# Attention scores in bursts of four heads, beside expert tiles and beside logits

**Profile.** The page is one execution under the profiler, slowest core; times in us unless marked ns, Lnnn a source line. Parts: engine busy times, 40 slices in busy tenths (PEclk is TensorE's granted clock), DMA queues, the critical chain, the costliest instruction groups (busy, mean ns, idle before and its releaser), DMA issues.

```text
span 319.4 us, 5521 instructions
## 1 busy us (share of the span) xinstructions
PE 298.2 (93%) x1711; PEld 195.0 (61%) x1711; DVE 218.1 (68%) x465; ACT 167.3 (52%) x250; POOL 193.8 (61%) x212
## 2 busy tenths in 40 slices
PE   7777999998999999999999999999899999999983
PEld 2466887976877777777777777777333333333332
DVE  3888877865866667766766686666468898884144
ACT  0677975802443222324432223342998978878950
POOL 4278790069996666698557765435547888886000
PEclk9999999869999999999999999999999999999999
DMA  7799999533446444443443444411699999999323
GB/s 221 259 399 336 358 292 411 228 88 110 133 132 196 134 132 132 134 132 134 132 131 131 134 160 140 131 59 47 192 314 263 145 197 203 152 210 197 71 98 133
DMA packets 29404, 57.51 MB, mean 180 GB/s; under 512 B 4928, under 2 KB 5056, under 8 KB 29248
## 3 DMA queue, kind: packets, MB, share of 16 engines
q1 hardware_dynamic: 19264, 37.49, 32.8%
q0 software_dynamic: 7728, 18.62, 27.7%
q10 hardware_dynamic: 2384, 1.04, 1.2%
HBM read 38.52 MB, written 18.61 MB: 179 GB/s over the span
## 4 chain that ended last, share of the span: by engine, by line
PE 70%; DVE 10%; POOL 8%; issue 4%; ACT 3%; ACTq 2%; DVEq 0%; POOLq 0%
PE ps_l L1200 28%; PE ps_o L1140 7%; PE ps_l L1057 7%; PE ps_l L1129 6%; PE ps_r L1111 5%; PE ps_l L1178 5%; DVE row_max L913 4%; POOL row_in L515 4%; PE ps_r L1087 3%; PE ps_r L1148 2%; PE ps_l L1042 2%; POOL row_mid L531 2%; ACT probs L704 2%; PE ps_r L1099 2%; POOL lay L349 1%
## 5 line engine op out<-in xcount | busy, mean ns | idle before, releaser
L1200 PE MATMUL ps_l<-w_split,t_hi 128*128 x312 | 100.1, 402 | 1.1 <-ACT t_hi L656 1.1
L913 DVE TENSOR_REDUCE row_max<-ps_r 128x1 f32<-128x512 f32 x128 | 82.3, 683 | 10.7 <-PE ps_r L1111 10.6
L661 ACT ACTIVATE row_mid<-row_mid 128x512 f32<-128x512 f32 x39 | 24.6, 632 | 102.1 <-DVE row_mid L934 102.1
L531 POOL TENSOR_TENSOR row_mid<-row_mid,bias_o 128x512 f32<-128x512 f32 x39 | 50.9, 1304 | 44.0 <-ACT row_mid L661 43.8
L704 ACT ACTIVATE probs<-ps_l 128x1024 f32<-128x1024 f32 x64 | 64.2, 1031 | 11.2 <-PE ps_l L1129 10.9
L1200 PEld LDWEIGHTS ps_l<-w_split,t_hi 128*128 128x128 f32 x312 | 55.7, 188 | 11.5 <-issue 1.6
L1200 PE MATMUL ps_l<-w_split,t_lo 128*128 x156 | 61.1, 392 | 0.0
L564 POOL DMA_INDIRECT acc<-expert_rows,slots_i x32 | 49.8, 1556 | 17.3 <-issue 8.8
L934 DVE TENSOR_TENSOR row_mid<-ps_l,bias_e 128x512 f32<-128x512 f32 x39 | 27.0, 692 | 41.5 <-PE ps_l L1200 41.5
L515 POOL DMA_INDIRECT row_in<-xn_rows,gather_i x39 | 40.7, 1044 | 23.8 <-DVE gather_i L878 17.5
L1111 PE MATMUL ps_r<-k_t,q_t 32*128 32x512 f32 x128 | 41.0, 491 | 0.6 <-DVE row_max L913 0.5
(11 more groups left out here) (169 smaller groups left out, 407.1 us busy)
## 6 DMA issues: line engine op xcount, KB each, us to landing
expert_rows<-row_mid SPq DMA_DIRECT2D x39, 256.0 KB, 2.0
w_split<-in_L_ffn_W_e_dram SPq DMA_DIRECT2D x8, 512.0 KB, 6.4
xn_rows<-row_mid SPq DMA_DIRECT2D x16, 256.0 KB, 6.6
w_split<-in_L_ffn_W_e_dram SPq DMA_DIRECT2D x4, 1024.0 KB, 9.5
acc<-in_L_attn_x_dram SPq DMA_DIRECT2D x16, 256.0 KB, 5.4
out_dram<-res SPq DMA_DIRECT2D x16, 256.0 KB, 3.0
row_in<-in_L_attn_x_dram SPq DMA_DIRECT2D x8, 256.0 KB, 5.5
w_split<-in_L_attn_x_dram SPq DMA_DIRECT2D x8, 256.0 KB, 9.5
```

Of the source, the lines that this page charges most:

```text
L531: pool.tensor_tensor(row_mid[:, n % 4, :], row_mid[:, n % 4, :], bias_o[:], ALU.add).then_inc(y_done, 1)
L913: dve.tensor_reduce(row_max[:, b % 2, h, i:i + 1], ring_bank(item), AX.X, ALU.max).then_inc(freed_by_dve, 1)
L1200: mm = pe.matmul(ps_y[:, n % 2, :], a[:, n % 2, ks], rhs, start=(k == 0), stop=(k == 3 * KC - 1))
```

**Timings so far.**

| what | before |
|---|---|
| median of 3 runs (lowest to highest) | 321.46 us (320.15 to 325.24) |
| profiled execution, its own time | 321.12 us |
| its span | 319.4 us, granted clock 0.987 |
| busy PE / DVE / ACT / POOL | 298.2 / 218.1 / 167.3 / 193.8 us |
| scores (L1111) | 128 matmuls, mean 491 ns, first at 98.0 us, last at 287.4 us |
| maxima (L913) | 128 reductions, mean 683 ns |
| PE busy of each 10 us, 100 to 220 us | 10.00 |
| DVE busy of each 10 us, 100 to 220 us | 5.58 to 7.56 |
| PE busy of each 10 us, 240 to 290 us | 9.33, 9.63, 9.42, 9.35, 9.71 |
| DVE busy of each 10 us, 240 to 290 us | 9.02, 9.01, 8.57, 8.78, 8.55 |
| chain that ended last, by engine | PE 70%, DVE 10%, POOL 8%, issue 4%, ACT 3% |

**Computes.**

```python
def _L0_attn_ref(x, ...):
    qk = (x @ Wqk_w.T + Wqk_b).reshape(b, n, H, E, 2)
    q = jnp.transpose(qk[..., 0], (0, 2, 1, 3))
    k = jnp.transpose(qk[..., 1], (0, 2, 1, 3))
    ...
    scores = jnp.einsum('bhqd,bhkd->bhqk', q, k)
    attn = jax.nn.softmax(scores, axis=-1) / HEAD_DIM ** 0.5
    out = jnp.einsum('bhsl,bhlv->bhsv', attn, v)
    ...
def _L0_ffn_ref(x, ...):
    _, top_idx = jax.lax.top_k(x @ W_gate + b_gate, TOP_K)
    y_all = jax.nn.relu(jnp.einsum('bsd,edh->bseh', x, W_e) + b_e)
    return jnp.take_along_axis(y_all, top_idx[..., None], axis=2).mean(axis=2)
...
xn = _layernorm(x)
x = x + _L0_attn_ref(xn, ...) + _L0_ffn_ref(xn, ...)
```

**Patch.** Behind every second expert tile go four scores, one for each head of a group, instead of two behind each; their maxima stay at two per tile. During the expert tiles ps_o is a fourth bank of the ring. Jobs of two parts move to the tiles between bursts. In attention, 64 scores are spread over 48 halves instead of 46, and each is chosen so that its head shares no 32-row group with the logits or another score of its half. VectorE's division of the outputs is one instruction for four tiles (two in the tail) instead of one per tile.

```diff
-FIRST_HALF, HALVES = 2, 46
+FIRST_HALF, HALVES = 2, 48
...
-                    (1, 0): [("max", 2, 0)], (2, 0): [("max", 2, 1)], (2, 5): [("max", 3, 0)], (3, 1): [("max", 3, 1)]}.get((b, u), [])
+                    (1, 0): [("max", 2, 0)], (2, 0): [("max", 2, 1)], (2, 5): [("max", 3, 0)], (3, 2): [("max", 3, 1)]}.get((b, u), [])
...
-            return {2: [("k", 0, 0), ("k", 0, 1)], 5: [("q", 0, 0), ("q", 0, 1)], 15: [("max", 0, 0)], 18: [("k", 1, 0)], 19: [("k", 1, 1)],
-                    20: [("q", 1, 0)], 21: [("q", 1, 1)], 23: [("max", 0, 1)], 31: [("max", 1, 0)], 33: [("k", 2, 0)], 34: [("k", 2, 1)],
-                    35: [("q", 2, 0)], 36: [("q", 2, 1)]}.get(n, [])
+            return {2: [("k", 0, 0), ("k", 0, 1)], 5: [("q", 0, 0), ("q", 0, 1)], 15: [("max", 0, 0)], 19: [("k", 1, 0), ("k", 1, 1)],
+                    21: [("q", 1, 0), ("q", 1, 1)], 23: [("max", 0, 1)], 31: [("max", 1, 0)], 33: [("k", 2, 0), ("k", 2, 1)],
+                    35: [("q", 2, 0), ("q", 2, 1)]}.get(n, [])
+
+        def batch_scores(b, first, count):
+
+            return [("score", b, HG * (a // (HG * QT)) + a % HG, a // HG % QT) for a in range(first, first + count)]
...
-                if 0 <= n - SCORES_AT[b] < H * QT // 2:
-                    at = [2 * (n - SCORES_AT[b]) + k for k in range(2)]
-                    return [("score", b, HG * (a // (HG * QT)) + a % HG, a // HG % QT) for a in at]
+                k = n - SCORES_AT[b]
+                if 0 <= k < H * QT // 2 and k % 2 == 0:
+                    return batch_scores(b, 2 * k, HG)
             return []
 
+        def tile_maxima(n):
+
+            for b in range(2):
+                k = n - SCORES_AT[b]
+                if 0 <= k < H * QT // 2:
+                    return batch_scores(b, 2 * k, 2)
+            return []
+
         def spread_scores():
 
             halves = [[] for t in range(2 * 2 * HG * B)]
-            groups = [(b, g) for b in range(2, B) for g in range(G)]
-            left = {bg: [(i, j) for i in range(QT) for j in range(HG)] for bg in groups}
+            left = [("score", b, g * HG + j, i) for b in range(2, B) for g in range(G) for i in range(QT) for j in range(HG)]
             for k in range(HALVES):
                 t = FIRST_HALF + k
                 for n in range(2 * H * QT * k // HALVES, 2 * H * QT * (k + 1) // HALVES):
-                    b, g = groups[n // (HG * QT)]
-                    beside = [ij for ij in left[b, g] if (ij[1] < HG // 2) == (t % 2 == 1)]
-                    i, j = (beside or left[b, g])[0]
-                    left[b, g].remove((i, j))
-                    halves[t].append(("score", b, g * HG + j, i))
+                    taken = [item[2] % HG for item in halves[t]] + [2 * (t % 2), 2 * (t % 2) + 1]
+                    item = [item for item in left if item[2] % HG not in taken][0]
+                    left.remove(item)
+                    halves[t].append(item)
             return halves
...
-        ring_no = {item: n for n, item in enumerate(ring)}
+        in_tiles = sum(len(tile_scores(n) + tile_jobs(n)) for n in range(NS))
+        in_bank = {item: n % (RING + 1) if n < in_tiles else (n - in_tiles) % RING for n, item in enumerate(ring)}
+        user_before = {item: [other for other in ring[:n] if in_bank[other] == in_bank[item]][-1:] for n, item in enumerate(ring)}
...
-            return ps_r[:, ring_no[item] % RING, :]
+            return ps_r[:, in_bank[item], :] if in_bank[item] < RING else ps_o[:]
...
-                for i in range(QT - 1):
-                    dve.tensor_tensor(exact[:, i], sums[:, i, :, 0:HE], o_inv[:, i, :].unsqueeze(2).to_broadcast([P, HG, HE]), ALU.mult).then_inc(dve_step, 1)
-                    steps[0] += 1
-                i = QT - 1
-                dve.tensor_tensor(exact[:, i], sums[:, i, :, 0:HE], o_inv[:, i, :].unsqueeze(2).to_broadcast([P, HG, HE]), ALU.mult).then_inc(freed_by_dve, 1)
-                dve.wait_ge(dve_step, steps[0])
+                dve.tensor_tensor(exact, sums[:, :, :, 0:HE], o_inv[:].unsqueeze(3).to_broadcast([P, QT, HG, HE]), ALU.mult).then_inc(freed_by_dve, 1)
...
-                if kt == 0 and n > 0:
+                if n == 0:
+                    wait_kept(pe, [item for item in ring if in_bank[item] == RING][-1])
+                elif kt == 0:
                     pe.wait_ge(o_kept, 2 * b + g)
```

More of the change, by code:

```diff
@@ L299, in wait_bank @@
         def wait_bank(eng, item):
-            if ring_no[item] >= RING:
-                wait_kept(eng, ring[ring_no[item] - RING])
+            for other in user_before[item]:
+                wait_kept(eng, other)
         def wait_filled(eng, job):
@@ L937, in _ @@
                         late_low(NW + 2 + n)
-                    for item in tile_scores(n - 1):
+                    for item in tile_maxima(n - 1):
                         maximum(item)
-                        for g in range(G):
-                            if item == group_scores[item[1], g][-1]:
-                                lay_max(item[1], g)
+                        if item == group_scores[item[1], item[2] // HG][-1]:
+                            lay_max(item[1], item[2] // HG)
             def lay_o(b, g):
@@ L1001, in lay_half @@
                 link(dve.reciprocal(o_inv[:, ts], sums[:, ts, :, HE]))
[L1002 to L1005, removed]
+                link(dve.tensor_tensor(exact[:, ts], sums[:, ts, :, 0:HE], o_inv[:, ts].unsqueeze(3).to_broadcast([P, QT // 2, HG, HE]), ALU.mult))
                 link(dve.tensor_copy(o_tok[:, ts, cs].bitcast(F32R), o_exact[:, ts, cs]))
```

**Effect.** Run time went down by 3.0%.

The changed kernel takes 312.19 us (median of 4 runs, 310.9 to 313.77) against 321.29 us for the kernel before: a ratio of 0.9704, 95% interval 0.9659 to 0.9748. The predicted time was 312.6 us.

The account below looks back on a forecast made before the run. The prediction took TensorE as the bound beside the expert tiles. From 321.5 us it subtracted 6.9 us for sixteen pairs and 2.0 us for attention, giving 312.6 us, range 309 to 317.

Parts of the forecast that it names:

- TensorE bounds that stretch: Beside the expert tiles: TensorE is busy 10.00 of every 10 us from 100 to 220 us, so work removed there shortens the kernel one for one.
- A burst costs what a pair costs: Beside the expert tiles: four scores on four row groups hold TensorE as long as two, 0.43 us.
- The price of a pair: Beside the expert tiles: each pair holds TensorE 0.43 us; sixteen pairs go, saving 6.9 us.
- No wait for banks in the expert tiles: Expert tiles: last two maxima begin some 2.0 us after a tile's product, TensorE needs about 3.2 us, so no wait.
- Attention's 2 us: Attention: unshared rows and fewer VectorE multiplies win 2 us in all, part of the gain becoming waiting.
- scores that share rows with the logits: Attention: shared rows stretch two scores from 0.43 to 0.69 us, 0.26 us each; about six such pieces, 1.6 us.
- the joined divisions: Attention: VectorE loses three small multiplies per head group, 0.39 us in the chain, seven times.

**Why the prediction was right in its sum and not in all its steps.**

The time, 312.19 us, came out within 0.5 us of the forecast of 312.6 us, because one term was too small and another arrived only in part. That the two errors nearly cancelled is luck. Below, entry is attention from its first logits to the third set of products with the values, and middle is from there to the last two sets.

**Main cause: sixteen interruptions of the expert products are gone.** Shown. With the bursts divided into pairs again, and all else of the change kept, the kernel took 320.24 us (0.9925 of before), and the stretch from the first score to the first logits 124.90 us, as before (125.01); with bursts it is 115.97 us. With attention's part of the change taken back and the bursts kept, the kernel took 315.17 us (0.9769). TensorE bounds that stretch, as forecast: it was busy for 10.00 of every 10 us from 100 to 220 us before, and from 100 to 210 us in the changed kernel.

**A burst costs what a pair costs: right.** The pair held TensorE for 0.43 us, the burst of four for 0.44. Four scores on four row groups start within 0.01 us of each other. The Trainium skill, TensorEngine Tiling (Array Packing), Key Properties, says that different tiles can load weights and multiply in parallel; the trace agrees.

**The price of a pair: too small.** The forecast took 16 x 0.43 = 6.9 us, from the pair's start to the start of the next transposes. The stretch between the products of two tiles is 0.58 us without a pair and 1.16 us with one, so a pair costs 0.58 us: 0.09 are lost entering it and 0.06 leaving it. 16 x 0.58 = 9.3 us; the traces show 9.04. Both stretches stood in the trace of before, and the right reading was their difference, with the transition on either side. The same section of that page says that a change of tiling mode drains the engine. That would fit the 0.15 us; no run here isolates it.

**No wait for banks in the expert tiles: right.** All sixteen bursts take the same 1.16 to 1.17 us between the products of two tiles. The fourth bank and the moved jobs, with pairs, changed the stretch by 0.1 us.

**One of the sixteen became a wait: missed.** At the last tile VectorE's own work from bias to bias (two maxima, the laying out of maxima, the next bias) takes 3.63 us. With the pair TensorE took nearly that long, 3.42 us; without it, it takes 2.72 and waits, and the second logits come 1.87 us after the first instead of 1.18. Of 9.04 us, 0.69 are given back there.

**Attention's 2 us: about right in the middle, wrong in one of its two reasons, mostly lost at the entry.** The middle of attention won 2.42 us, and the whole change without its bursts 2.4 us. But the forecast put 1.6 us of it down to scores that share rows with the logits, reading a burst stretched from 0.43 to 0.69 us as such a case. The plan of the kernel before has only two halves of 46 that share rows, and this burst is in neither: its scores use the first two row groups, its logits the last two. The stretch was a wait for a bank. Timeline of the kernel before, all engines: the earlier score in the bank that the stretched burst needs, its maximum (the second of two, with the result after it), and the burst's loads of weights:

```profile
256.93 0.50 PE L1111 MATMUL ps_r<-k_t,q_t 32*128 32x512 f32 x1
256.95 1.28 DVE L913 TENSOR_REDUCE row_max<-ps_r 128x1 f32<-128x512 f32 x2
...
258.02 0.44 PEld L1111 LDWEIGHTS ps_r<-k_t,q_t 32*128 32x128 f32 x2
258.19 0.69 DVE L974 TENSOR_TENSOR res<-ps_r,acc 128x512 f32<-128x512 f32 x1
```

The ring has three banks, so the burst's second score takes the bank of the score of 256.93 us, three users back. That one's maximum ends at 258.23, and the second load of weights (0.18 us long, ending at 258.46) starts at 258.28; the products with the values follow 0.43 us behind that, at 258.71. The changed kernel, in which no half shares rows, still has such bursts:

```profile
225.09 0.69 DVE L925 TENSOR_REDUCE row_max<-ps_r 128x1 f32<-128x512 f32 x1 [0.76 <-issue]
...
225.53 0.79 PE L1114 MATMUL ps_r<-k_t,q_t 32*128 32x512 f32 x2
```

Here the maximum ends at 225.78, and the products with the values start at 226.26, 0.73 us behind the burst's start. What did win there: with the old spread alone put back the middle took 73.00 us, with the divisions single as well 74.13, against 71.93 for the whole change and 74.35 before. So the joined divisions, which the forecast named too, and the new spread give about 1.1 us each, in single traces whose middles scatter by 0.3 us. How much of the spread's part is due to two more halves and how much to the two without shared rows was not tried.

**The clock: not forecast.** At attention's entry the changed kernel's TensorE was busy for 0.99 and 1.16 us of two stretches of 2 us, and the granted clock then fell to 0.50 (1.2 GHz) for about 3.5 us. With six unread products in those waits the clock stayed at 1.00 (2.4 GHz), the entry was 1.33 us shorter and the kernel took 311.14 us; its ratio to before, 0.9645, has an interval that overlaps that of the change, so the 1.33 us rest on the trace. The Trainium skill, TensorE: Matmul & The Clock Gate, "HAM oscillation — how this bites in real kernels", tells of waits between bursts of matmuls that let the clock fall; the trace agrees. But TensorE in the kernel before was busy only 0.83 us in the two from 224 us, and its trace shows no fall (the clock is the last number but two):

```profile
224.00:226.00 2.00, 0.83 (x7) 0.38 (x5) 0.18 (x1) 1.79 (x3) 1.08 (x1) 1.00 0.07 26
```

The change with pairs again, whose second logits follow the first after 1.18 us as before, shows one. So the fall is not the bursts' doing alone. Mean granted clocks point the same way: 0.971 to 0.988 in executions of the kernel before, 0.972 to 0.981 in those of the changed one, 0.986 to 0.988 in those with the unread products. The trace of before seems to be one of those that kept their clock.

So the entry took 1.99 us back, and attention's net gain in the two traces was 0.57 us (96.35 to 95.78 us from the first logits on) instead of 2.0. The pairs gave 2.1 us more than forecast (9.04 for 6.9), and by that chance the sum came out.

**What to carry to other kernels.**

Price an interruption of a stream of matmuls by the difference of two stretches that the trace already has, one with and one without it, not by the span of the interrupting instructions. Where small matmuls on separate row groups cost the same for two as for four, gather them to the widest burst that the banks allow, and count the interruptions. Before giving a stretched burst a cause, look up its bank's last user, and look at the last iteration of a stage, where the next engine's own chain may be what remains.

**What the runs showed of the hardware.**

A score on 32 rows and 512 columns holds TensorE as long alone, in a pair or in a burst of four: 0.42, 0.43 and 0.44 us from its start to that of the matmuls behind it. One alone, after a wait for a bank, in the kernel before:

```profile
242.58 0.49 PE L1111 MATMUL ps_r<-k_t,q_t 32*128 32x512 f32 x1 [0.46 <-DVE row_max L913]
243.00 1.05 PE L1140 MATMUL ps_o<-probs,proj 128*9 128x512 f32 x8
```

The products of full height with as many columns follow each other every 0.23 us. So one score alone costs nearly two full products.

Six products of no use, in waits of TensorE, made attention's entry 1.33 us shorter, since those behind them ran at twice the clock (1.00 instead of 0.50): eight products with the values took 1.05 us instead of 1.90.
